# Two cross-attention layers on one core: steps cut into one-engine pieces, 125 contracted rows, a new order

## The chip, the core and the metric

The kernel runs on one core of one Trainium2 chip. The core has five engines with a queue each, which run side by side and meet through semaphores: TensorE (PE: matmuls into PSUM, with its weight loads shown apart as PEld), VectorE (DVE), ScalarE (ACT), GpSimd (POOL) and SyncE (SP, which here issues nearly all transfers). An engine takes its own instructions strictly in the order in which they are written. The metric is the device time of one execution in microseconds; the time of a kernel is the median of its runs.

## What is computed

x is 4 batches x 256 tokens x 160 features, the context 4 x 64 x 96. Two transformer layers run one after the other, each with self-attention, cross-attention to the context, and a gated feed-forward of width 640; 20 heads of 8 features. Layer 0 is plain float32. Layer 1 rounds q, k and v to 8 bits by one scale for the whole tensor, and rounds the softmax's weights too, by a scale that needs the largest weight of the whole tensor:

```python
h1 = _ln(x, n1_g, n1_b)                       # layer 0
x = _attn(h1, h1, q1, k1, v1, o1_w, o1_b, heads) + x
x = _attn(_ln(x, n2_g, n2_b), context, q2, k2, v2, o2_w, o2_b, heads) + x
x = (a * gelu(g)) @ ff_w2 + ff_b2 + x         # a, g = split(_ln(x) @ ff_w1 + ff_b1)

q, k, v = fq_sym(x @ Wq), fq_sym(ctx @ Wk), fq_sym(ctx @ Wv)   # layer 1, both attentions
w = softmax(q k^T * dh ** -0.5)
w = fq_zero(w)                                # round(w / delta), delta = max(w) / 255
out = w v
```

## The kernel before

The four attentions are numbered 0 to 3 (0 and 1 in layer 0, 2 and 3 in layer 1; even ones are self-attention). The batch's four sequences are the blocks b = 0 to 3. Nothing is written in a fixed order: `tasks()` lists every step (a stage, a key, the engines it uses with a time each, and what it waits for), `whole_plan()` walks them greedily, and picks at each turn the ready step with the lowest cost. The cost is a weighted wait of the engines (`WAITING`), less a part of the path behind the step (`PER_WAY`), less a number for its stage and attention (`ADVANTAGE`). Each engine's block then goes through this one plan and emits its own part of every step, so a step that has work on several engines stands at the same place in all their queues. PSUM's eight banks are given out by the same plan.

In layer 0, q and k are split into three bf16 parts (L1172 to L1330), written to memory (`sendq`, `sendk`) and fetched again with the parts of one head on 72 partitions (`fetchq`, `fetchk`: L808 and L822 by the profile's lines); SP waits for a write to land before it fetches. `score` contracts those 72 rows (L968) and VectorE takes the row's maximum from PSUM (L1441). `maxrow` turns the maxima, splits them in three and SP puts them into rows 72 to 74 of Q (L831). `exp` computes the scores again, transposed and with the maxima subtracted by those three rows against ones in K (L1005, 75 rows), and ScalarE exponentiates into E (L1213), a ring of eight slots of 128 x 512. `pv` sums with v (L1049, L1042), whose extra column of ones gives the sum. `out1`, `out2`, `out3` transpose, divide, and project; `norm` is a normalization whose reciprocal root is POOL's (L651, L652; `rstd`), its subtraction VectorE's (L1309) and its transposes TensorE's (L864, L865).

In layer 1 every attention has two passes. In the first, `score` contracts 8 rows (attention 2, L955) or 128 padded rows (attention 3, L970), `maxturn` turns the maxima into three rows, `exp` and `pv` sum the exponentials with a selector instead of v (selS, selX), `rows` brings the sums to Z, and `wmax` finds the largest weight. `lrow` writes maximum and log of the sum into the rows; the second pass then exponentiates to weights in units of delta, VectorE rounds each of them (L1465) from E into a second ring of eight, EB, and `pv` sums with the rounded v. An exponential of attention 2 is a step of two slots, its rounding part of the same step. `quant` finds a tensor's scale, `round` rounds q or k and `turn` transposes it.

Of the kernel before, what the change touches and what calls it, by code (L numbers as in the profile page):

```python
# [31 lines left out]
KP = 96  # L32
# [7 lines left out]
RING = 8  # L40

# [8 lines left out]
WAITING = {"PE": 1.5086, "ACT": 0.3333, "DVE": 0.413, "POOL": 0.0943, "SP": 0.0953}  # L50
PER_WAY = 0.0421
ADVANTAGE = {("band", 3): 11.4, ("columns", 0): 9.7, ("ctxk", 1): -1.4, ("ctxk", 3): 0.1, ("ctxv", 1): 0.2,
             ("ctxv", 3): -0.4, ("down", 0): 2.0, ("down", 1): -0.2, ("exp", 2): 1.1, ("fetchk", 0): 9.1,
             ("fetchk", 1): 13.7, ("fetchq", 0): 0.5, ("fetchq", 1): -0.4, ("gate", 0): -1.1, ("gate", 1): -0.3,
             ("gelu", 0): 1.7, ("gelu", 1): 4.9, ("load", 0): -5.1, ("load", 1): -1.4, ("load", 2): 6.9,
             ("load", 3): 1.0, ("load", 4): 4.8, ("lrow", 2): 2.3, ("lrow", 3): 6.4, ("mask", 3): -0.4,
             ("maxrow", 0): 0.1, ("maxrow", 2): -2.8, ("maxrow", 3): -1.0, ("maxturn", 2): 0.9, ("maxturn", 3): 1.8,
             ("norm", 2): -0.4, ("norm", 3): 0.9, ("norm", 4): -1.5, ("norm", 5): -0.4, ("out1", 1): 0.6,
             ("out1", 2): 0.1, ("out2", 0): -0.1, ("out2", 2): -0.2, ("out3", 0): 0.6, ("out3", 1): 0.3,
             ("out3", 2): -0.8, ("out3", 3): -0.9, ("projk", 0): 0.9, ("projq", 0): 0.4, ("projq", 1): 0.1,  # L60
             ("projq", 2): -2.2, ("projq", 3): -0.2, ("projv", 2): -1.1, ("pv", 0): -1.7, ("pv", 2): -0.1,
             ("pv", 3): -0.1, ("quant", 3): -11.3, ("quantv", 2): 7.8, ("quantv", 3): 9.0, ("round", 2): 0.3,
             ("round", 3): -2.6, ("rows", 2): -7.7, ("rows", 3): -2.0, ("rstd", 0): 4.2, ("rstd", 1): 13.3,
             ("rstd", 3): 2.5, ("rstd", 5): 1.1, ("score", 2): 0.4, ("score", 3): 1.2, ("sendk", 1): 1.0,
             ("sendq", 1): -1.0, ("turn", 3): -0.2, ("wmax", 2): -7.3, ("wmax", 3): -4.4}
# [3 lines left out]
def tasks():  # L69
# [109 lines left out]
    for a in (2, 3):  # L179
        def quant(w, *deps):  # L180
            add("quant", (a, w), [("DVE", 0.25, 0), ("PE", 0.3, 0), ("DVE", 0.8 if w != "q" else 1.5, 0)], *deps)
# [49 lines left out]
def whole_plan():  # L231
# [34 lines left out]
    def ring_free(key):  # L266
# [10 lines left out]
        for i in range(slots(key)):  # L277
            if n + i < RING:
                continue
# [1291 lines left out]
```

## Time and profile before

| | us |
|---|---|
| median of 3 runs | 639.11 |
| lowest, highest | 632.88, 639.74 |
| profiled execution, its time | 633.58 |
| profiled execution, its span | 631.8 |
| mean granted clock of TensorE | 0.792 of full |
| busy: PE, PEld | 491.0, 337.6 |
| busy: DVE, ACT, POOL | 349.5, 317.3, 59.5 |

The span is cut by stages roughly so: to 35 us loads and first projections, to 192 layer 0's attentions, to 292 its feed-forward and the next projections, to 306 quantization, to 407 the first pass of attention 2, to 480 its second, to 542 the first pass of attention 3, to 580 its second, then the last feed-forward. The granted clock is 1.00 at 2.4 GHz and 0.50 at 1.2 GHz; a number between is a mean over the stretch. In a timeline row the first number is the start, the second the time from the first start to the last end of the xN instructions, and the brackets hold the idle time ahead of them and who ended it.

### The profile page before, as it was taken

How to read it: one execution, taken by the hardware profiler on the slowest of the kernel's cores; microseconds unless marked ns; L12 is line 12 of the kernel's file. 1: busy time of each engine (PE TensorE's matmuls, PEld its weight loads, DVE VectorE, ACT ScalarE, POOL GpSimd, SP SyncE). 2: the span in 40 equal slices, each digit the busy share in tenths (PEclk: the TensorE clock that was granted, in tenths of full speed). 3: DMA queues.
4: the chain of work that ended last, by engine and by line, in shares of the span. 5: the costliest groups of instructions: out<-in, count | busy, mean ns of one | idle time of the engine just before them, and what ended most of it. 6: DMA issues, size and time to landing. Idle time of an engine off the chain costs nothing.

```text
span 631.8 us, 10689 instructions
## 1 busy us (share of the span) xinstructions
PE 491.0 (78%) x3929; PEld 337.6 (53%) x3929; DVE 349.5 (55%) x816; ACT 317.3 (50%) x635; POOL 59.5 (9%) x105
## 2 busy tenths in 40 slices
PE   5587979899989978696566887646777478579998
PEld 3344655655775766585332333214445466457787
DVE  6588358393635561535998560156666574455432
ACT  3300735507755645323205669887885237495321
POOL 5340000000103120201000000000001300001000
PEclk9765679869999998896755559756558769799999
DMA  3556260602020200011000000000000000000000
GB/s 90 110 121 159 66 126 21 134 21 68 4 63 22 54 12 2 1 27 52 1 0 2 1 1 1 2 1 1 2 1 0 2 3 1 1 1 2 10 11 21
DMA packets 17038, 19.23 MB, mean 30 GB/s; under 512 B 2156, under 2 KB 14796, under 8 KB 16988
## 3 DMA queue, kind: packets, MB, share of 16 engines
q1 hardware_dynamic: 16860, 18.56, 13.0%
q8 instruction: 32, 0.52, 0.4%
q14 instruction: 18, 0.15, 0.1%
q0 software_dynamic: 128, 0.00, 0.0%
HBM read 14.45 MB, written 3.85 MB: 29 GB/s over the span
## 4 chain that ended last, share of the span: by engine, by line
PE 33%; DVE 16%; ACT 8%; issue 5%; POOL 0%; ACTq 0%; DVEq 0%; POOLq 0%
ACT E L1213 6%; DVE k_rg L1434 6%; PE bank L1105 4%; PE bank L1106 4%; PE bank L931 4%; PE bank L1049 3%; PE bank L1117 3%; PE bank L1042 2%; PE bank L997 2%; PE bank L1074 2%; PE bank L1011 1%; DVE k_rg L1441 1%; PE bank L887 1%; DVE xn L1309 1%; PE bank L888 1%
## 5 line engine op out<-in xcount | busy, mean ns | idle before, releaser
L1213 ACT ACTIVATE E<-bank,qs 128x512 f32<-128x512 f32 x200 | 120.9, 727 | 24.0 <-PE bank L997 17.6
L1441 DVE TENSOR_REDUCE mx<-bank 128x2 f32<-128x512 f32 (+1 forms) x100 | 60.6, 678 | 11.3 <-PE bank L968 11.3
L1213 ACT ACTIVATE E<-bank 128x512 f32<-128x512 f32 x100 | 52.0, 612 | 14.3 <-PE bank L1005 12.2
L1465 DVE TENSOR_SCALAR kx_rg<-E 128x512 bf16<-128x512 f32 x100 | 42.6, 427 | 28.0 <-ACT E L1213 25.0
L651 POOL TENSOR_SCALAR ve<-mv 128x2 f32<-128x2 f32 x24 | 5.5, 228 | 511.2 <-DVE mv L1289 511.1
L1434 DVE TENSOR_REDUCE k_rg<-bank 128x2 f32<-128x512 f32 x80 | 48.5, 681 | 3.1 <-PE bank L955 2.9
L1105 PE MATMUL bank<-hA,F1A 128*128 128x256 f32 x160 | 48.9, 387 | 0.2 <-ACT hB L1163 0.2
L1106 PE MATMUL bank<-hB,F1B 96*128 96x256 f32 x160 | 48.6, 385 | 0.0
L1181 ACT COPY Q<-bank 128x768 bf16<-128x768 bf16 x28 | 22.4, 804 | 51.9 <-PE bank L931 51.9
L931 PE MATMUL bank<-identb,Q 128*128 128x128 bf16 x280 | 28.5, 279 | 23.4 <-DVE Q L1396 11.5
L968 PE MATMUL bank<-k_rg,Q 72*128 72x256 bf16 x160 | 34.3, 381 | 10.7 <-DMA Q<-q_parts 6.0
L931 PEld LDWEIGHTS bank<-identb,Q 128*128 128x128 bf16 x280 | 24.4, 129 | 29.2 <-issue 28.5
L1231 ACT COPY outT<-bank 128x256 f32<-128x256 f32 x80 | 28.4, 395 | 15.1 <-PE bank L1049 9.8
L1049 PE MATMUL bank<-E,selS 128*32 128x256 f32 x320 | 29.9, 507 | 6.0 <-ACT E L1213 5.6
L1106 PEld LDWEIGHTS bank<-hB,F1B 96*128 96x128 f32 x160 | 30.9, 193 | 4.7
L1538 DVE SCALAR_TENSOR_TENSOR k_rg<-bank,cols,k_rg 128x256 f32<-128x256 f32 x25 | 12.1, 484 | 38.2 <-ACT k_rg L1263 38.2
L1105 PEld LDWEIGHTS bank<-hA,F1A 128*128 128x128 f32 x160 | 29.9, 194 | 5.3 <-issue 1.2
L968 PEld LDWEIGHTS bank<-k_rg,Q 72*128 72x128 bf16 x160 | 18.6, 128 | 25.4 <-issue 11.7
L864 PE MATMUL bank<-ident,xn 128*128 128x128 f32 x48 | 13.5, 305 | 23.7 <-DVE xn L1309 23.7
L997 PE MATMUL bank<-Q 11*128 11x256 bf16 x320 | 28.1, 366 | 4.6 <-DVE k_rg L1434 2.4
L1172 ACT CAST k_rg<-bank 80x512 bf16<-80x512 f32 x13 | 7.6, 583 | 47.3 <-PE bank L877 46.8
L1263 ACT ACTIVATE k_rg<-bank,cols 128x256 f32<-128x256 f32 x25 | 11.8, 474 | 37.8 <-PE bank L1106 37.8
(199 smaller groups left out, 946.0 us busy)
## 6 DMA issues: line engine op xcount, KB each, us to landing
Q<-q_parts SPq DMA_DIRECT2D x24, 240.0 KB
q_parts<-k_rg SPq DMA_DIRECT2D x8, 240.0 KB, 2.9
k_rg<-k_parts SPq DMA_DIRECT2D x8, 160.0 KB
k_parts<-k_rg SPq DMA_DIRECT2D x5, 240.0 KB, 4.8
k_rg<-k_parts SPq DMA_DIRECT2D x4, 240.0 KB
k_rg<-k_parts SPq DMA_DIRECT2D x8, 80.0 KB
F1A<-in_L_xattn_ff_w SPq DMA_DIRECT2D x1, 640.0 KB, 7.2
F1A<-in_L_xattn_Wff SPq DMA_DIRECT2D x1, 640.0 KB, 4.4
```

Source lines behind the costliest of these rows:

```text
L931: last = turn(o[:, g, 128 * i:128 * i + 128], src.rearrange("p h c -> p (h c)"), identb[:, :])
L968: last = mm(p[:, w * j:w * j + w], Q[0:r, b, h, s], kt, start=True, stop=True)
L997: last = mm(ps[k][:, N * j:N * j + N], KT[r, b, g, 128 * j:128 * j + 128], QT[r, b, g, :], start=True, stop=True)
L1049: last = mm(p[32 * k:32 * k + 32, 0:N], lhs, src[:, ring[k], N * j:N * j + N], start=first and j == 0, stop=final and j == 1)
L1105: mm(p[:, o:o + N], F1A[:, 128 * c:128 * c + 128], hA[:, tok], start=True, stop=False)
L1106: last = mm(p[:, o:o + N], F1B[:, 128 * c:128 * c + 128], hB[:, tok], start=False, stop=True)
L1181: copy(flip_to(stage, key, 0), flipped(stage, key, 0)).then_inc(*done)
L1213: A(E[:, i % RING, :], bank(stage, key, k)[:, :], ACT.Exp, scale=SCALE if a < 2 else qs[:, a - 2, 8:9]).then_inc(*release(stage, key, k))
L1231: copy(outT[a % 2][:, g, :], bank(stage, key)[:, 0:N]).then_inc(*release(stage, key))
L1434: V.tensor_reduce(mz[:, 2 * b:2 * b + 2, 2 * u + k], bank(stage, key, k)[:, :].rearrange("p (f w) -> p f w", w=w), X, ALU.max, negate=True ...
L1441: V.tensor_reduce(dst, bank(stage, key)[:, :].rearrange("p (f w) -> p f w", w=w), X, ALU.max, negate=True).then_inc(*release(stage, key))
L1465: V.tensor_scalar(EB[:, r % RING, :], E[:, i % RING, :], MAGIC, -MAGIC, ALU.add, ALU.add).then_inc(rounded, 1)
```

## The change

1. Several steps are cut in two, with a counter each: `norm` into `xn` (VectorE) and `norm` (TensorE, ScalarE); `quant` into `peak` and `quant`; `wmax` into `zmin` and `wmax`; the split of the maxima or log sums into `parts`, ahead of `maxturn` and `lrow`; the rounding of an exponential into `even`, which may stand later than its exponential.
2. The first layer's scores contract 125 rows instead of 72, and its exponentials 128 instead of 75: the three rows of maxima move to rows 125 to 127, K is filled with ones on partitions 64 to 127, and Q with zeros there, by one fill of VectorE (block 0) and three of POOL, for which the fetches of q wait.
3. The planner's numbers are others, and so the order is.

```diff
+ROWS = 125
-WAITING = {"PE": 1.5086, "ACT": 0.3333, "DVE": 0.413, "POOL": 0.0943, "SP": 0.0953}
+WAITING = {"PE": 1.5733, "ACT": 0.2382, "DVE": 0.413, "POOL": 0.0719, "SP": 0.1333}
-ADVANTAGE = {("band", 3): 11.4, ("columns", 0): 9.7, ("ctxk", 1): -1.4, ("ctxk", 3): 0.1, ("ctxv", 1): 0.2,
+ADVANTAGE = {("band", 3): 7.0, ("columns", 0): 1.5, ("context", 0): 13.3, ("ctxk", 1): -1.4, ("ctxk", 3): -0.4,
...
-            add("exp", (a, rounds, b, u), [("PE", 0.23, 0), ("ACT", 1.16 if a == 2 else 0.58 if v else 0.5, 0)]
-                + ([("DVE", 0.68 if a == 2 else 0.34, -0.34 if a == 2 else 0)] if rounds else []), first, ("exp", (a, rounds, b, u - 1)),
+            add("exp", (a, rounds, b, u), [("PE", 0.23, 0), ("ACT", 1.16 if a == 2 else 0.58 if v else 0.5, 0)], first, ("exp", (a, rounds, b, u - 1)),
                 ("exp", (a, rounds, b - 1, n - 1)), ("context", 0))
+            if rounds:
+                add("even", (a, rounds, b, u), [("DVE", 0.68 if a == 2 else 0.34, 0)],
+                    ("exp", (a, rounds, b, u)), ("even", (a, rounds, b, u - 1)), ("even", (a, rounds, b - 1, n - 1)))
...
-        add("norm", (i, b), [("DVE", 0.5, 0), ("PE", 0.45, 0), ("ACT", 0.9, 0)], ("rstd", (i, b)), ("norm", (i, b - 1)))
+        add("xn", (i, b), [("DVE", 0.5, 0)], ("rstd", (i, b)))
+        add("norm", (i, b), [("PE", 0.45, 0), ("ACT", 0.9, 0)], ("xn", (i, b)), ("norm", (i, b - 1)))
...
-            add("maxturn", (a, b), [("DVE", 0.45, 0), ("PE", 0.6, 0), ("ACT", 0.83, -0.83 - HOP), ("DVE", 0.45, 0.38)],
-                ("score", (a, b, n - 1)), ("maxturn", (a, b - 1)))
+            add("parts", (a, False, b), [("DVE", 0.45, 0)], ("score", (a, b, n - 1)))
+            add("maxturn", (a, b), [("PE", 0.6, 0), ("ACT", 0.83, -0.83 - HOP), ("DVE", 0.45, 0.38)],
+                ("parts", (a, False, b)), ("maxturn", (a, b - 1)))
...
-            g.memset(KH[64:KP, 0, :, :].bitcast(F32), ONES2).then_inc(made_k, 1)
+            g.memset(KH[64:128, 0, :, :].bitcast(F32), ONES2).then_inc(made_k, 1)
...
             for k in rstds[2:B]:
                 rstd(*k)
+            for b in range(1, B):
+                g.memset(Q[64:128, b, :, :].bitcast(F32), 0.0).then_inc(made_q, 1)
+                pool.wait_ge(made_q, b)
...
                     sp.wait_ge(sent[0], on_way[0])
+                    sp.wait_ge(*((made_q, b) if b else (made_q0, 1)))
...
-                    r = 9 * DH
+                    r = ROWS
...
-                    r = slice(0, 9 * DH + 3)
+                    r = slice(0, ROWS + 3)
...
                         V.memset(V0[:, :, :, DH:DH + 1], 1.0).then_inc(made_v, 1)
+                        V.memset(Q[64:128, 0, :, :].bitcast(F32), 0.0).then_inc(made_q0, 1)
...
-                elif stage == "exp" and key[1]:
+                elif stage == "even":
                     for k in range(slots(key)):
-                        i, r = ex[stage, key] + k, rd_no[stage, key] + k
-                        drained(dve, stage, key, k)
+                        i, r = ex["exp", key] + k, rd_no[stage, key] + k
+                        drained(dve, "exp", key, k)
```

VectorE at the start, before: v_rg is v's array, BN is the variance, L1309 the normalization of a block, L1327 to L1330 the split of k or q of block 0.

```order
L1317 MEMSET v_rg 128x2560
L1318 MEMSET v_rg 128x80
L1288 BN_STATS st<-x 128x6
L1289 BN_AGGR mv<-st 128x2
L1288 BN_STATS st<-x 128x6
L1289 BN_AGGR mv<-st 128x2
L1327 TENSOR_TENSOR k_rg<-bank,k_rg 80x512
L1329 CAST k_rg<-k_rg 80x2x256
L1330 TENSOR_TENSOR k_rg<-k_rg 80x2x256
```

The same place now (lines of the changed kernel; L1331 is the normalization, L1350 to L1353 the split):

```order
L1339 MEMSET v_rg 128x2560
L1340 MEMSET v_rg 128x80
L1341 MEMSET Q 64x2560
L1310 BN_STATS st<-x 128x6
L1311 BN_AGGR mv<-st 128x2
L1310 BN_STATS st<-x 128x6
L1311 BN_AGGR mv<-st 128x2
L1331 TENSOR_SCALAR xn<-x,mv,rs 128x160 x2
L1350 TENSOR_TENSOR k_rg<-bank,k_rg 80x512
L1352 CAST k_rg<-k_rg 80x2x256
L1353 TENSOR_TENSOR k_rg<-k_rg 80x2x256
```

The fill of Q and the normalization of block 1, which waits for POOL, now stand ahead of the first split of k.

TensorE in attention 2's first pass, before: L955 the scores (four matmuls a unit), L931 transposes, L997 the exponentials' matmuls (four a unit), L1049 a group of sums.

```order
L955 MATMUL bank<-Q 128x256 x80
L931 MATMUL bank<-identb,Q 128x128 x10
L887 MATMUL bank<-WA,hA 128x160
L888 MATMUL bank<-WB,hB 128x160
L887 MATMUL bank<-WA,hA 128x160
L888 MATMUL bank<-WB,hB 128x160
L900 MATMUL bank<-WC,k_rg 128x160 x2
L931 MATMUL bank<-identb,Q 128x128 x10
L955 MATMUL bank<-Q 128x256 x12
L997 MATMUL bank<-Q 128x256 x16
L955 MATMUL bank<-Q 128x256 x24
L1049 MATMUL bank<-E,selS 32x256 x8
```

Now (L977 the scores, L953 transposes, L1019 the exponentials' matmuls, L1071 the sums):

```order
L977 MATMUL bank<-Q 128x256 x56
L953 MATMUL bank<-identb,Q 128x128 x10
L977 MATMUL bank<-Q 128x256 x8
L1019 MATMUL bank<-Q 128x256 x16
L977 MATMUL bank<-Q 128x256 x36
L953 MATMUL bank<-identb,Q 128x128 x10
L977 MATMUL bank<-Q 128x256 x8
L1071 MATMUL bank<-E,selS 32x256 x8
```

Block 0's maxima are turned after 14 units of scores instead of 20, its first four exponentials follow after 16 instead of 23, and the first group of sums after 27 instead of 29.

VectorE at the start of the rounded pass of attention 2, before: L1392 to L1396 split log sums (40 columns: block 0, 120: the other three), L1401 evicts a transpose, L1465 rounds, L1517 evicts an output.

```order
L1396 TENSOR_TENSOR Q<-k_rg,Q 128x40
L1401 COPY Q<-bank 128x512
L1465 TENSOR_SCALAR kx_rg<-E 128x512 x20
L1392 SCALAR_TENSOR_TENSOR Q<-k_rg,qs 128x120
L1393 TENSOR_TENSOR k_rg<-k_rg,Q 128x120
L1394 SCALAR_TENSOR_TENSOR k_rg<-k_rg,qs 128x120
L1395 CAST Q<-k_rg 128x120
L1396 TENSOR_TENSOR Q<-k_rg,Q 128x120
L1401 COPY Q<-bank 128x512 x2
L1465 TENSOR_SCALAR kx_rg<-E 128x512 x8
L1517 TENSOR_SCALAR at<-bank,qs 128x128 x2
```

Now (L1417 to L1421 the split, L1426 the eviction, L1490 the rounding, L1544 the output):

```order
L1417 SCALAR_TENSOR_TENSOR Q<-k_rg,qs 128x120
L1418 TENSOR_TENSOR k_rg<-k_rg,Q 128x120
L1419 SCALAR_TENSOR_TENSOR k_rg<-k_rg,qs 128x120
L1420 CAST Q<-k_rg 128x120
L1421 TENSOR_TENSOR Q<-k_rg,Q 128x120
L1360 TENSOR_REDUCE am<-k_rg 128x1
L1426 COPY Q<-bank 128x512
L1490 TENSOR_SCALAR kx_rg<-E 128x512 x6
L1426 COPY Q<-bank 128x512
L1490 TENSOR_SCALAR kx_rg<-E 128x512 x2
L1426 COPY Q<-bank 128x512 x2
L1490 TENSOR_SCALAR kx_rg<-E 128x512 x20
```

All log sums are split before the first eviction, the other evictions fall among the first block's roundings, and the later roundings stand in runs of 20 instead of 8 and 12.

## Rows read from the trace of the kernel before

**Rows 1.** The page: TensorE's busy time; TensorE's granted clock in 40 slices, in tenths.
```profile
PE 491.0 (78%) x3929; PEld 337.6 (53%) x3929; DVE 349.5 (55%) x816; ACT 317.3 (50%) x635; POOL 59.5 (9%) x105
...
PEclk9765679869999998896755559756558769799999
```

**Rows 2.** Windows of 10 and of 2 us: busy time of each engine, clock.
```profile
core 0: us, PE busy (x) PEld busy (x) DVE busy (x) ACT busy (x) POOL busy (x), PEclk, DMA share, GB/s
...
50.00:60.00 10.00, 8.95 (x39) 5.05 (x40) 8.33 (x16) 0.00 (x0) 0.00 (x0) 0.50 0.72 191
...
170.00:180.00 10.00, 10.00 (x59) 8.34 (x52) 2.20 (x4) 6.61 (x16) 0.00 (x0) 1.00 0.16 39
...
340.00:350.00 10.00, 8.28 (x76) 2.49 (x76) 8.39 (x15) 3.58 (x7) 0.00 (x0) 0.50 0.01 2
...
508.00:510.00 2.00, 2.00 (x46) 2.00 (x44) 2.00 (x5) 0.00 (x0) 0.00 (x0) 0.55 0.04 8
510.00:512.00 2.00, 0.92 (x23) 0.74 (x19) 2.00 (x5) 0.80 (x1) 0.00 (x0) 1.00 0.00 0
```

**Rows 3.** Timeline, layer two's first pass: start, us, engine, line, out<-in.
```profile
306.81 24.00 DVE L1434 TENSOR_REDUCE k_rg<-bank 128x2 f32<-128x512 f32 x40
...
336.05 4.74 ACT L1213 ACTIVATE E<-bank,qs 128x512 f32<-128x512 f32 x8
...
342.94 1.94 PE L1049 MATMUL bank<-E,selS 128*32 128x256 f32 x16
```

**Rows 4.** Timeline of the start: VectorE, the first k write, POOL.
```profile
5.42 0.63 DVE L1309 TENSOR_SCALAR xn<-x,mv,rs 128x160 f32<-128x160 f32 x2 [1.24 <-POOL rs L652]
...
11.47 2.19 DVE L1317 MEMSET v_rg<- 128x2560 f32 x1 [0.60 <-issue]
...
15.16 0.71 POOL L652 TENSOR_TENSOR rs<-ve,mhalf 128x2 f32<-128x2 f32 x1
...
16.48 0.33 SPq L787 DMA_DIRECT2D k_parts<-k_rg  x1
```

**Rows 5.** Timeline of TensorE and ScalarE in layer one; last row, layer two.
```profile
50.95 3.15 PE L968 MATMUL bank<-k_rg,Q 72*128 72x256 bf16 x14 [4.03 <-DMA Q<-q_parts]
...
61.02 1.14 PE L876 MATMUL bank<-hA,WA 128*80 128x256 f32 x2
...
68.50 1.94 PE L1049 MATMUL bank<-E,v_rg 128*32 128x256 f32 x16
...
71.01 2.06 ACT L1213 ACTIVATE E<-bank 128x512 f32<-128x512 f32 x4
...
78.44 1.07 PE L1049 MATMUL bank<-E,v_rg 128*32 128x256 f32 x16
...
88.34 3.15 PE L968 MATMUL bank<-k_rg,Q 72*128 72x256 bf16 x14 [3.88 <-DMA k_rg<-k_parts]
...
93.15 0.87 PE L1094 MATMUL bank<-WA,oA 128*128 128x160 f32 x2 [0.38 <-ACT oB L1252]
...
119.41 1.03 PE L1005 MATMUL bank<-Q,k_rg 75*128 75x256 bf16 x8 [1.84 <-DMA Q<-mr]
...
151.20 1.06 PE L1011 MATMUL bank<-Q,kx_rg 75*64 75x256 bf16 x16 [0.58 <-DMA Q<-mr]
...
531.60 1.04 PE L1011 MATMUL bank<-Q,k_rg 128*64 128x256 bf16 x16
```

**Rows 6.** Timeline, start of the rounded pass and a later block.
```profile
412.57 0.42 DVE L1401 COPY Q<-bank 128x512 bf16<-128x512 bf16 x1 [1.48 <-PE bank L931]
...
427.64 0.37 ACT L1231 COPY outT<-bank 128x256 f32<-128x256 f32 x1 [1.01 <-PE bank L1049]
...
428.83 0.68 DVE L1396 TENSOR_TENSOR Q<-k_rg,Q 128x120 bf16<-128x120 f32 x1
...
430.49 0.80 ACT L1181 COPY Q<-bank 128x768 bf16<-128x768 bf16 x1 [2.48 <-PE bank L931]
...
453.43 0.37 ACT L1231 COPY outT<-bank 128x256 f32<-128x256 f32 x1 [0.74 <-PE bank L1049]
```

More of the change, by code:

```diff
@@ L277, in ring_free, with even_free @@
         for i in range(slots(key)):
-            if n + i < RING:
-                continue
-            e = exps[n + i - RING]
-            user = ("exp", e) if e[1] else group(e)
-            if user not in done:
-                return None
-            at = max(at, done[user])
-            if e[1] and key[1] and len(rounds) + i >= RING:
-                if group(rounds[len(rounds) + i - RING]) not in done:
-                    return None
-                at = max(at, done[group(rounds[len(rounds) + i - RING])])
+            if n + i >= RING:
+                e = exps[n + i - RING]
+                user = ("even", e) if e[1] else group(e)
+                if user not in done:
+                    return None
+                at = max(at, done[user])
+        return at
+    def even_free(key):
+        at, n = 0.0, len(rounds)
+        for i in range(slots(key)):
+            if n + i >= RING:
+                if group(rounds[n + i - RING]) not in done:
+                    return None
+                at = max(at, done[group(rounds[n + i - RING])])
         return at
@@ L299, in whole_plan @@
                 continue
-            if stage == "exp":
-                r = ring_free(key)
+            if stage in ("exp", "even"):
+                r = ring_free(key) if stage == "exp" else even_free(key)
                 if r is None:
@@ L332, in whole_plan @@
             exps += [key] * slots(key)
-            if key[1]:
-                rounds += [key] * slots(key)
+        if stage == "even":
+            rounds += [key] * slots(key)
         if parts_of(t):
@@ L922, in _ @@
                     else:
-                        pe.wait_ge(parts_in, parts_no[stage, key] + 1)
+                        part = ("parts", (a, stage == "lrow", min(b, 1) if stage == "lrow" else b))
+                        pe.wait_ge(parts_in, parts_no[part] + (3 if stage == "lrow" and b else 1))
                     for k in range(2):
@@ L1023, in _ @@
                     if rnd:
-                        pe.wait_ge(rounded, rd_no["exp", units[-1]] + slots(key))
+                        pe.wait_ge(rounded, rd_no["even", units[-1]] + slots(key))
                     else:
@@ L1036, in _ @@
                     src = EB if rnd else E
-                    ring = [((rd_no if rnd else ex)["exp", u] + i) % RING for u in units for i in range(slots(key))]
+                    ring = [((rd_no["even", u] if rnd else ex["exp", u]) + i) % RING for u in units for i in range(slots(key))]
                     first, final = not sums or g == 0, not sums or g == G - 1
```

150 lines of the change are left out of this document (81 added, 69 removed).

## The prediction

> **What bounds the kernel now.** I read the page first. TensorE is busy 78% of the span, VectorE and ScalarE about half, and TensorE's granted clock is full in about half of the slices only [rows 1]. No engine is full throughout, so every stage has its own bound and the question is what each waits for. The windows give the clock. From 50 to 60 us TensorE is busy 8.95 us at a clock of 0.50, that is 1.2 GHz, and nearly all it runs there are first-layer scores that contract 72 rows; from 340 to 350 us it is at 0.50 too, with scores of 8 and 11 rows. Against that stand the last attention's scores, which contract 128 rows: at 508 to 510 us the clock stands at 0.55, on its way up, and at 510 to 512 at 1.00, which is 2.4 GHz [rows 2]. The groups by form then say what a stage costs elsewhere: VectorE takes a maximum every 0.60 us (40 reductions in 24.00 us [rows 3]), and eight exponentials of layer two take ScalarE 4.74 us, 0.59 each [rows 3].
>
> Then the timeline, stretch by stretch. At the start the work hangs on one chain of transfers: the first k write is issued at 16.48, and behind it and five more transfers that wait for one another the second block's scores start at 50.95, with 4.03 us of idle TensorE before them [rows 4, 5]. In layer one TensorE later waits 3.88 us for a k fetch and 1.84 us for the row of maxima [rows 5]. In layer two VectorE runs 40 reductions in a row from 306.81, and only then do exponentials start (336.05) and the first group of sums (342.94) [rows 3]. In the rounded pass ScalarE is the busiest engine and waits where the order makes it: 1.01 and 2.48 us at the end of the first block, 0.74 in a later one [rows 6].
>
> **The change part by part.**
>
> *More rows.* A matmul does not get longer: 16 matmuls of 75 rows took 1.06 us and 16 of 128 rows 1.04 us, same columns, full clock [rows 5]. The fills of k grow from 32 to 64 partitions at 2560 elements each, and a fill's time goes by its elements per partition, so nothing. New are four fills of Q. Three are POOL's, some 2.2 us each by VectorE's fill of the same length [rows 4], 6.7 us together; behind them in POOL's queue stand fills that nothing needs before the first attention's output, whose projection runs at 93.15 [rows 5], so they cost nothing; without that cover they would cost 6.7. The fourth is VectorE's, and it stands ahead of the first variance.
>
> *Start.* VectorE now does the Q fill, then the variance, then waits for POOL's reciprocal root and normalizes block 1, all ahead of the split of k on which the first write hangs. That is 2.2 for the fill, 1.3 for POOL (0.71 [rows 4] and the addition and hand-overs around it), 0.63 for the two normalizations [rows 4]: **+4.2 us** on the k write, and since every transfer behind it waits for the one ahead, on the scores of blocks 0 and 1 (55.1 instead of 50.95). The split of k for block 2 also goes ahead of the first 20 reductions; they then end near 54, still under the new arrival, so that costs nothing. Bounds: +2 if the transfers run faster later, +7 if the split's wait is not covered.
>
> *Order in layer one.* Between the last exponential of block 0 and the scores of block 2 the new order puts the context's k, its v, the output's transposes and eight exponentials, more than 8 us of work; the k fetch's wait of 3.88 should go, and most of the 1.84. I take **-4.5**, bounds 0 and -5.7.
>
> *Clock in layer one.* With 125 rows the scores look, for the clock, like the 128-row ones, or they do not. The trace has no 125-row matmul. Nearest are 72 rows, at half clock throughout, and 128 rows, at full clock by 510 us [rows 2]; 125 is by far nearer to 128, so I take the rise. Scores themselves gain nothing, VectorE sets their pace (0.60 per 512 columns, against 0.45 on TensorE even at half clock, 14 matmuls of 256 columns in 3.15 us [rows 5]). What gains is the work behind them. The q projection from 61.02 takes 3.5 us at half clock until the exponentials, 1.75 at full: -1.7. A group of sums took 1.94 at half and 1.07 at full; with 1.8 for the matmuls of its four exponentials it goes from 3.8 to ScalarE's 2.4 (2.06 for four, and a copy), twice: -2.8 [rows 5]. The output projection of block 0 (93.15) and three similar stretches at half clock give about -1 each. Sum -8.5 at most, 0 at least; I take **-7**. What hides the rest is ScalarE.
> The Trainium skill, page "TensorE: Matmul & The Clock Gate", says under "What's actually happening" that the clock follows how busy the array has been, and under "LDWEIGHTS (loading the stationary operand)" that the contraction's rows do not matter to time. The second agrees with the two rows of 16 matmuls; by the first, rows would not raise the clock and this term would be nothing, which is a rival below. The trace speaks against it: the engine was busy nine tenths from 50 to 60 us and stayed at half.
>
> *Layer two, first pass.* Block 0's maxima are now turned after four units of block 1, not after all ten. Exponentials can start near 323 instead of 336.05, but E holds eight slots, so four units, and the first sums stand behind 27 score units. TensorE can be four units ahead (eight banks), so VectorE must have done 23 units, 46 reductions at 0.60: 306.8 + 27.6 + 1.5 for the turns' evictions = 336, against 342.94 [rows 3]. Two more units remain to be done (1 us). What follows is TensorE's at half clock, as before: **-6**, bounds 0 (the stage ends by TensorE's work whatever its start) and -9.
>
> *Layer two, rounded pass.* Both splits of the log sums now stand ahead of the first turn's eviction, and the first exponential waits for it: five more operations, the last of them 0.68 and the others shorter or like it, and one maximum of 0.5, some 3.1 us; 1.48 of them lie under the wait for TensorE's turn [rows 6]: +1.7. In return the three other turns come inside block 0, and ScalarE's waits of 1.01 and 2.48 go: -3.1 with a shorter one. Rounding in runs of 20 behind the exponentials keeps later exponentials fed; of the wait of 0.74 in each of three blocks I take all: -2. Together **-3.4**, bounds +4 (see below) and -7.
>
> *The rest.* Normalizing apart from its transposes, the peaks apart from their scales, context v moved from the first pass of layer two to the start of the last attention, scores of its four blocks ahead of the first exponentials: each a microsecond one way or the other, none with a wait in the trace that it clearly removes. **-1**, bounds +3 and -4.
>
> Sum: +4.2 - 4.5 - 7 - 6 - 3.4 - 1 = -17.7. The profiled execution took 633.6 us (span 631.8), so 615.9. It was a quick one: the three runs' median is 639.1, 5.5 above it. I do not know which of the two levels new runs fall on, so I add half of that: **619 us**.
>
> **The rivals.**
> 1. *Rows don't raise the clock* (the page's rule). All but the -7 stands: 622.9, with half the distance 626. For it: a stretch of projections with full rows at 61 to 64.5 did not rise either; against it the 508 to 512 rows. 0.22.
> 2. *The start's delay stands and the early work buys nothing*: TensorE's work in layer one is what it is, fetches land late because everything is 4.2 later, and layer two's first pass ends by TensorE. Then +4.2 - 3.4 - 1 and -3 of the clock: 630, with half the distance 633; up to 637 with +7 at the start. For it: nearly full TensorE in 50 to 80. 0.14.
> 3. *The clock falls where it is full now.* From 100 to 240 us the page shows full clock in nearly every slice [rows 1], and TensorE is the bound there: from 170 to 180 us, in the feed-forward's gates, it is busy all 10.00 us at 1.00 [rows 2]. At half clock such a stretch takes twice the time. The new order has other gaps there; if the clock is lost for 25 us of that work, +25 against the rest's -10.7 without the gain of the clock in the scores: 648, and from 10.7 us of lost work on the change is slower than before. For it: the slices at 6 and 7 right behind that stretch, where TensorE has gaps [rows 1]; against: those gaps are waits for normalizations, and these come earlier in the new order. 0.12.
> My forecast (606 to 626) has the rest, 0.52.
>
> **How the numbers follow.** A change of 1% is 6.4 us, so 632.7 and 645.5 are the edges of what this kernel's runs can tell. The forecast and rival 1 lie under 632.7 whole, and of rival 2 a part: 0.76 faster. Rival 2's rest and a little of rival 3: 0.14 same. 0.10 slower. The low end adds the lower bounds of the two largest terms (-3 in layer two's first pass, -5 in the rounded pass and the rest) to the sum and takes the quick level: 607. The high end takes in rivals 1 and most of 2: 637. Outside are rival 3 and the tail below, 0.2 together.
>
> **What would show it.** The first k write near 20.7 instead of 16.48 and block 1's scores near 55; a granted clock above 0.9 by the end of block 1's scores; no wait of TensorE over 1 us for k at block 2; the first sums of layer two near 336 minus whatever was won before; eight exponentials every 4.74 us through the turn of the first rounded block. It would be wrong if the clock stays at 0.50 through the scores of blocks 0 and 1, if ScalarE waits in the rounded pass for slots that VectorE has not rounded since it stands at the output's evictions, or if the time from the last score of layer two to its last sum does not shrink.

## The result and the profile after

The changed kernel took 607.75 us (median of 4 runs, 606.91 to 611.8) beside 639.42 us for the kernel before: ratio 0.9542, 95% interval 0.9497 to 0.9588. In the run *again* below, the same kernel once more, it was 0.9555 (0.9515 to 0.9594). The forecast was 619 with a range of 607 to 637 and 0.76 on faster: the time is inside, 0.75 us above the low end. The profiled execution took 608.12 us, 25.5 under that of before.

The page of the changed kernel, span and engines, then two rows of the slices (to be read beside [rows 1]):

```profile
span 606.4 us, 10693 instructions
...
PE 475.2 (78%) x3929; PEld 317.9 (52%) x3929; DVE 354.9 (59%) x817; ACT 317.0 (52%) x635; POOL 65.6 (11%) x108
...
PE   3756786878898996888755899747898479689998
...
PEclk9775899999799999899955565775557869799999
```

TensorE has 16 us less of busy time for the same matmuls, so more of them ran at the higher clock; ScalarE has the same 317 us in a shorter span.

The start and layer one, from the timeline (start, us, engine, line, operation, what it waited for):

```profile
21.33 0.33 SPq L807 DMA_DIRECT2D k_parts<-k_rg  x1
...
31.57 4.63 DVE L1331 TENSOR_SCALAR xn<-x,mv,rs 128x160 f32<-128x160 f32 x2 [1.20 <-POOL rs L669]
31.60 6.79 POOL L693 MEMSET Q<- 64x2560 f32 x3
...
55.57 0.80 PE L990 MATMUL bank<-k_rg,Q 125*128 125x256 bf16 x3 [4.79 <-DMA Q<-q_parts]
...
95.31 0.60 PE L990 MATMUL bank<-k_rg,Q 125*128 125x256 bf16 x4 [2.67 <-DMA k_rg<-k_parts]
```

Against [rows 4, 5]: the first k write is 4.85 us later, block 1's scores 4.62, and the k fetch of block 2 is still waited for, 2.67 us in place of 3.88. Two things were not foreseen. Two normalizations beside POOL's fills of Q took 4.63 us, where [rows 4] had 0.63. And the scores of block 1 wait for q's transfer, not for k's.

Layer two's first pass and the first rounding, VectorE but for two rows of ScalarE and TensorE:

```profile
304.38 7.85 DVE L1459 TENSOR_REDUCE k_rg<-bank 128x2 f32<-128x512 f32 x13
...
323.18 4.73 ACT L1235 ACTIVATE E<-bank,qs 128x512 f32<-128x512 f32 x8 [2.37 <-PE bank L1019]
...
336.59 1.94 PE L1071 MATMUL bank<-E,selS 128*32 128x256 f32 x16
...
398.35 0.32 DVE L1497 TENSOR_REDUCE amr<-k_rg 128x1 f32<-128x160 f32 x1 [23.92 <-ACT k_rg L1256]
...
407.40 0.43 DVE L1490 TENSOR_SCALAR kx_rg<-E 128x512 bf16<-128x512 f32 x1 [1.59 <-ACT E L1235]
```

The rounded pass of the changed kernel by windows (busy us and count of PE, PEld, DVE, ACT, POOL, then granted clock, DMA share, GB/s), and ScalarE's waits in it (who <- whom: us in total, times, longest), first of the kernel before (414 to 477 us), then of the changed one (407 to 460 us):

```profile
430.00:440.00 10.00, 9.27 (x84) 4.61 (x80) 7.74 (x21) 10.00 (x22) 0.00 (x0) 0.50 0.00 1
440.00:450.00 10.00, 9.71 (x85) 4.74 (x84) 7.35 (x24) 10.00 (x22) 0.92 (x2) 0.50 0.01 2
```

```profile
ACT E L1213 <- PE bank L997: 3.4, 6, 1.0
ACT outT L1231 <- PE bank L1049: 3.0, 6, 1.0
ACT Q L1181 <- PE bank L931: 2.7, 2, 2.5
```

```profile
ACT E L1235 <- PE bank L1019: 2.7, 1, 2.7
```

ScalarE is busy 10.00 us of 10 in these windows and in the three others from 410 to 460 us: it is the bound there now, and its 9.1 us of waits are gone but for one ahead of the first exponential.

**How exact a trace is here.** Six experiments below and *again* have the changed kernel's order and code up to layer two's first maxima. In the eight traces these begin at 304.38, 304.93, 305.86, 306.85, 306.99, 308.42, 308.64 and 308.83 us, mean 306.9. So a single trace says nothing of 2 us in layer one, and the 2.4 us between the traces of before (306.81) and after are not a measurement of it. Layer two's first pass, from there to the minimum of its sums, is not exact either: in the eight traces that have it in one and the same new order it took 91.3 to 95.3 us. Its rounded pass repeats much better: from the first rounding to the end of the last it took 63.6 to 63.9 us in all four traces with the old order, and 54.3 to 54.4 in all eight with the new. Layer one is therefore judged by timed runs, layer two by stages, with that spread kept in mind.

### The profile page after: what moved, and what is told of

It reads as the page before. It is cut to its first block, busy times and chain, and to the rows that moved or that the text cites. A ratio compares the mean times of both kernels' runs of the same rounds, so it can differ in the third digit from the quotient of the medians.

```text
span 606.4 us, 10693 instructions
## 1 busy us (share of the span) xinstructions
PE 475.2 (78%) x3929; PEld 317.9 (52%) x3929; DVE 354.9 (59%) x817; ACT 317.0 (52%) x635; POOL 65.6 (11%) x108
## 4 chain that ended last, share of the span: by engine, by line
PE 28%; DVE 17%; ACT 9%; issue 5%; POOL 0%; ACTq 0%; DVEq 0%; POOLq 0%
ACT E L1235 6%; DVE k_rg L1459 6%; PE bank L1071 4%; PE bank L1128 4%; PE bank L1127 4%; PE bank L1139 3%; PE bank L1019 2%; DVE k_rg L1466 2%; PE bank L953 2%; PE bank L1064 1%; DVE k_rg L1398 1%; PE bank L1033 1%; ACT outT L1253 1%; DVE kx_rg L1490 1%; DVE Q L1399 1%
## 5 line engine op out<-in xcount | busy, mean ns | idle before, releaser
L1490 DVE TENSOR_SCALAR kx_rg<-E 128x512 bf16<-128x512 f32 x100 | 38.1, 422 | 15.9 <-ACT E L1235 9.4
L990 PE MATMUL bank<-k_rg,Q 125*128 125x256 bf16 x160 | 29.5, 321 | 17.1 <-DMA Q<-q_parts 6.5
L953 PE MATMUL bank<-identb,Q 128*128 128x128 bf16 x280 | 26.6, 264 | 18.2 <-DVE Q L1421 7.1
L1019 PE MATMUL bank<-Q 11*128 11x256 bf16 x320 | 31.7, 381 | 11.4 <-ACT E L1235 6.3
L1253 ACT COPY outT<-bank 128x256 f32<-128x256 f32 x80 | 29.8, 440 | 17.0 <-PE bank L1071 8.6
L1331 DVE TENSOR_SCALAR xn<-x,mv,rs 128x160 f32<-128x160 f32 x48 | 25.4, 571 | 19.3 <-POOL rs L669 19.3
L1071 PE MATMUL bank<-E,selS 128*32 128x256 f32 x320 | 32.7, 548 | 4.8 <-ACT E L1235 3.7
L953 PEld LDWEIGHTS bank<-identb,Q 128*128 128x128 bf16 x280 | 21.7, 119 | 24.0 <-issue 20.3
L1183 ACT ACTIVATE hA<-bank,cols 128x256 f32<-128x256 f32 x24 | 13.5, 562 | 38.0 <-PE bank L886 38.0
L977 PE MATMUL bank<-Q 8*128 8x256 bf16 x160 | 21.9, 380 | 14.1 <-DVE k_rg L1459 10.9
```

Source lines behind the costliest of these rows:

```text
L953: last = turn(o[:, g, 128 * i:128 * i + 128], src.rearrange("p h c -> p (h c)"), identb[:, :])
L990: last = mm(p[:, w * j:w * j + w], Q[0:r, b, h, s], kt, start=True, stop=True)
L1019: last = mm(ps[k][:, N * j:N * j + N], KT[r, b, g, 128 * j:128 * j + 128], QT[r, b, g, :], start=True, stop=True)
L1071: last = mm(p[32 * k:32 * k + 32, 0:N], lhs, src[:, ring[k], N * j:N * j + N], start=first and j == 0, stop=final and j == 1)
L1253: copy(outT[a % 2][:, g, :], bank(stage, key)[:, 0:N]).then_inc(*release(stage, key))
L1331: last = V.tensor_scalar(xn[:, tile, :], x[:, tile, :], mv[:, tile, 0:1], rs[:, tile:tile + 1], ALU.subtract, ALU.mult)
```

## The experiments

Each was timed against the kernel before on the same chip (*rows72*, *order0*, *order1*, *start* on one chip, *order2*, *turns2*, *order3*, *start2* on a second, the other four on a third). Times in us at 637 us for the kernel before come from ratios; a difference of two ratios has the root of the sum of their squared half intervals.

| run | what it is | ratio (95%) | first maxima, layer two | minimum of sums | first rounding | end of last rounding | scores, last attention | second minimum | first rounding | end of trace |
|---|---|---|---|---|---|---|---|---|---|---|
| (before) | | | 306.81 | 406.98 | 414.59 | 478.47 | 506.31 | 540.27 | 553.48 | 629.02 |
| order0 | old order, 125 rows | 0.9954 (0.9929 to 0.9980) | 307.76 | 407.37 | 414.98 | 478.76 | 507.88 | 540.62 | 553.84 | 629.28 |
| order1 | new order in layer one | 0.9917 (0.9880 to 0.9954) | 306.85 | 406.08 | 413.70 | 477.48 | 509.26 | 542.53 | 555.74 | 631.18 |
| order2 | and in the first pass | 0.9927 (0.9895 to 0.9960) | 305.86 | 404.64 | 412.24 | 475.84 | 507.42 | 540.18 | 553.40 | 629.34 |
| turns2 | order2, turns early | 0.9895 (0.9842 to 0.9947) | 308.83 | 407.66 | 416.61 | 478.58 | 510.30 | 543.56 | 556.77 | 632.31 |
| order3 | and in the rounded pass | 0.9676 (0.9630 to 0.9721) | 308.42 | 400.79 | 409.83 | 464.17 | 491.64 | 525.17 | 538.38 | 613.91 |
| (after) | all of it | 0.9542 (0.9497 to 0.9588) | 304.38 | 398.35 | 407.40 | 461.78 | 489.63 | 521.21 | 530.51 | 604.11 |
| again | the changed kernel | 0.9555 (0.9515 to 0.9594) | 308.64 | 399.92 | 408.98 | 463.36 | 491.29 | 521.99 | 531.29 | 604.88 |
| rows72 | new order, 72 rows | 0.9678 (0.9642 to 0.9714) | 311.99 | 405.14 | 414.21 | 468.64 | 496.25 | 526.96 | 536.27 | 609.39 |
| ctxback | context in first pass | 0.9549 (0.9507 to 0.9591) | 306.99 | 404.49 | 413.47 | 467.40 | 494.23 | 524.93 | 534.24 | 607.84 |
| lrow3 | turns ahead, last attention | 0.9607 (0.9571 to 0.9644) | 304.93 | 400.22 | 409.60 | 463.98 | 491.85 | 522.55 | 533.99 | 608.39 |
| start | early k write | 0.9521 (0.9481 to 0.9560) | 303.82 | 396.05 | 405.12 | 459.47 | 487.04 | 517.75 | 527.07 | 600.67 |
| start2 | early k and q writes | 0.9536 (0.9484 to 0.9587) | 306.10 | 400.71 | 410.07 | 464.50 | 492.40 | 523.10 | 532.40 | 606.02 |
| start3 | no fills of Q on POOL | 0.9512 (0.9479 to 0.9545) | 303.94 | 397.03 | 406.08 | 460.44 | 488.10 | 518.80 | 528.12 | 601.72 |

(The columns are times in the timeline: the starts of the first reduction of layer two's scores, of the reduction of Z to a minimum, of the first rounding, then the end of the last rounding of that pass, then starts again; the last one is that of the last addition to x.)

**Do the rows raise the clock?** *rows72* is the changed kernel with one number changed:

```diff
-ROWS = 125
+ROWS = 9 * DH
```

> The changed kernel, with its order and its fills, whose first-layer scores contract 72 rows again (the maxima's three rows stand at 72 to 74). Theory (rows raise the clock): the stretches at full clock before 110 us go, TensorE is busy some 10 us longer before the layer-two scores, and the kernel takes 4 to 8 us more than the changed one, 612 to 616 us. Rival (the clock rose for another reason, the new order, and rows buy nothing): clock and time stay, 607 to 609 us. A third way: the clock is lost, but the waits that ate its gain in the changed kernel give it back, so the time moves by less than 2 us.

Measured: 0.9678 against 0.9542, 8.7 us more, plus or minus 3.7 (7.8 against *again*). Windows of the changed kernel:

```profile
60.00:70.00 10.00, 7.21 (x44) 4.69 (x42) 9.65 (x19) 3.38 (x7) 0.00 (x0) 1.00 0.20 57
...
100.00:110.00 10.00, 8.17 (x41) 4.95 (x40) 9.19 (x18) 2.16 (x5) 0.00 (x0) 0.83 0.16 26
130.00:140.00 10.00, 6.93 (x45) 4.37 (x46) 9.90 (x22) 1.60 (x3) 0.93 (x2) 1.00 0.01 2
```

and of *rows72*:

```profile
60.00:70.00 10.00, 9.55 (x44) 5.92 (x42) 9.64 (x19) 2.52 (x5) 0.00 (x0) 0.72 0.18 50
...
100.00:110.00 10.00, 9.02 (x31) 5.50 (x32) 8.63 (x17) 1.59 (x3) 0.00 (x0) 0.50 0.06 12
130.00:140.00 10.00, 10.00 (x48) 7.46 (x46) 9.21 (x20) 1.22 (x3) 0.93 (x2) 0.53 0.01 2
```

From 130 to 140 us, in block 3's scores, TensorE is busy all 10.00 us near half clock with 72 rows and 6.93 us at full clock with 125, for 48 and 45 matmuls of the same program. In *again* the clock of that window is 0.83 with 7.14 us busy, so one window is not exact; from 35 to 300 us the mean is 0.92 and 0.90 in the two traces of the changed kernel against 0.85 in *rows72*, and TensorE is busy 213.46 and 215.18 us against 223.73. The first maxima of layer two stand at 311.99, 3.2 us behind the latest of the eight. The rival is out. (The number changes the scores from 125 to 72 rows and the exponentials from 128 to 75; which of the two matters more was not tested.) If busy is read as time, that goes against the Trainium skill's page "TensorE: Matmul & The Clock Gate", which under "What's actually happening" ties the clock to how busy the array has been: here the engine with the longer busy time has the lower clock.

*order0* asks the same in the old order:

```diff
-    plan = whole_plan()
+    plan = ORDER      # the order of the kernel before, each new piece where the whole step stood
```

> The changed kernel's code (125 rows, its fills, separate counters) in the order of the kernel before, each split step's pieces where the whole step stood. Theory: the rows alone give some -7 us and VectorE's fill of Q ahead of the first split of k takes 2.2, so 5 us under the kernel before, ratio 0.992. Rival (rows buy nothing without the order): 2 us over it, ratio 1.003.

Measured: -2.9 us, plus or minus 1.6; the theory had -5, the rival +2. It carries VectorE's fill of Q in the start as well (first k write at 19.43, 3 us late), so the rows are worth 3 to 6 us there, by how much of that delay reaches the end. The rival's +2 is excluded, and the theory's -5 lies just outside too. The mean clock from 35 to 300 us is 0.90, against 0.84 in the kernel before.

**Layer one's order.** *order1* takes `ORDER` from the changed kernel up to `score 2.0.0`, the rest as the kernel before has it.

> The changed kernel's order up to the first score of layer two, from there the order of the kernel before. By the two traces, in which the first maxima of layer two stand 2.4 us apart, this is 2.4 us under the kernel before, ratio 0.996; by the terms of the prediction (4.2 - 4.5 - 7) it is 7.3 under it, ratio 0.989. If the new order of layer one buys anything over the old with 125 rows, this kernel is under the one with the old order by as much.

Measured: -5.3 us against before, -2.4 plus or minus 2.9 against *order0*. The prediction's terms for the two differences were -2.6 (the rest of the start, +1.9, and -4.5) and -7.3 in all: both within their intervals. The second difference can't be told from nothing either; the trace's wait for k at block 2 stayed (3.19 us here, 2.67 in the changed kernel), so a part of the -4.5 is not where I saw it.

**The first pass.** *order2* goes on with the new order up to `zmin 2`.

> The changed kernel's order up to the minimum of layer two's sums, from there the order of the kernel before. Theory: the new order of the first pass saves 6 us over the kernel with the new order in layer one alone (ratio 0.9917), so 0.982. Rival (a part of the gain of layer one's clock only shows from here, or the first pass ends by TensorE's work): 0.988 or more.

Measured: +0.6 us against *order1*, plus or minus 3.1: the rival. Its timeline at the end of the pass shows why:

```profile
399.35 1.02 PE L1280 MATMUL bank<-pick,outT 128*128 128x20 f32 x4 [0.56 <-ACT outT L1448]
400.20 1.41 PE L1123 MATMUL bank<-WC,k_rg 96*128 96x160 f32 x4
...
401.40 2.34 PE L1129 MATMUL bank<-WC,ctxT 96*128 96x160 f32 x8
...
404.64 0.31 DVE L1699 TENSOR_REDUCE amr<-k_rg 128x1 f32<-128x160 f32 x1
```

Here the context's k and v projections of the last attention, which the new order does later and the old one inside this pass, came together ahead of the minimum, and that costs 4.3 us: from the end of the last sum to the minimum it is 5.85 us, and 1.55 in *order3*, which has them later. Without them the pass takes 92.4 us, with them 98.8, and 99.2 to 100.2 in the old order. So I put them back into the changed kernel.

```diff
 score2.1 6-9
+ctxk 3
...
 exp2.2 0-3
+ctxv 3.0
+ctxv 3.1
...
 parts 2.True.1
-ctxk 3
...
 peak 3.q
-ctxv 3.0
-ctxv 3.1
```

> The changed kernel with the context's k and v projections of the last attention put back into layer two's first pass, where they stood before (k behind the scores of block 1, v behind the first exponentials of block 2). In the run order2 they stood together at the end of the pass and took 3.9 us there. Theory A (the prediction's: the pass is 6 us shorter since the maxima are turned early): nothing to +1 us. Theory B (the pass is shorter because this work left it): +3 to +5 us, 611 to 613.

Measured: the pass takes 97.5 us instead of 91.3 to 95.3 (eight traces with the new order, mean 93.2), but the ratio is that of the changed kernel, 0.9549 against 0.9555, -0.4 us plus or minus 3.7. By the stage theory B holds: with this work in its old place the pass takes 97.5 us in the new order and 99.2 to 100.2 (mean 99.7) in the old one, so of the 6 us that it got shorter some 2 come from the early maxima and 4 are work that left it. That is one trace, and the eight are spread over 4 us, so neither part is exact. By the time the two can't be told apart. In the trace *ctxback* wins 1.6 us back later: 0.5 between first and last rounding (53.9 us against 54.4) and 1.1 from there to the last attention's scores. How much of the pass's 6 us the kernel really gained stays open: the interval allows nothing as well as 3 us for this work.

**The rounded pass.** The turns of the log sums and the lag (how far a group of sums stands behind the exponentials that it sums) were changed together, so *turns2* does the turns alone, on top of *order2*:

```diff
 parts 2.True.0
+parts 2.True.1
 lrow 2.0
 ...
 exp2R.0 6, even2R.0 6
+lrow 2.1
+lrow 2.2
 exp2R.0 7, even2R.0 7
+lrow 2.3
 ...
 exp2R.0 8-9, pv2R.0 3-4
-parts 2.True.1
-lrow 2.1
-lrow 2.2
...
-lrow 2.3
```

> As the run order2, but in layer two's rounded pass the split of the log sums of blocks 1 to 3 and the turns 1 to 3 stand where the changed kernel has them (behind the seventh and the eighth exponential of block 0); exponentials, roundings and sums keep the order of before. Theory: ScalarE's two waits of 2.7 us for these turns go and the first exponential is 1.4 later: 1 to 2 us under order2, and the period of a block of the rounded pass stays near 15.8 us. Rival (the turns were the whole of it): 8 us or more under order2.

> The changed kernel's order up to the scales of the last attention's k, from there the order of the kernel before. Theory: sums that stand three to four exponentials later let ScalarE run without a wait, a block takes 13.3 us instead of 15.8, and the kernel is 8 us under order2, 6 to 7 under turns2; ratio near 0.969. Rival: what was won in the rounded pass is lost in the turn to the last attention, which starts when VectorE's normalizations are done: 3 us or less under order2.

Measured: *turns2* -2.0 us against *order2*, plus or minus 3.9; *order3* -14.0 against *turns2*, plus or minus 4.4, of which some 4.3 are the context's projections. By stages: minimum to first rounding 7.6 us in the old order, 8.95 in *turns2*, 9.05 in *order3* and after, so the first exponential's delay is +1.4; first rounding to the end of the last 63.6 (*order2*), 62.0 and 54.3. The turns bring -1.6 there and the rest of the new order, the lag above all, -7.6. From the first exponential to the end of the last, ScalarE is busy 55.85 of 62.22 us in *turns2* and all 53.45 in *order3*: 6.4 us of the gain are idle time that went, and 2.4 are four copies that stand behind the last exponential now. Another 4.3 us lie between the last rounding and the last attention's scores (31.7 and 27.5); the kernel before has 27.8 there, so I don't put them down to the order (see the last section). ScalarE in *turns2*, windows and waits (416 to 477 us):

```profile
440.00:450.00 10.00, 7.06 (x60) 3.49 (x58) 7.17 (x19) 9.03 (x19) 1.00 (x2) 0.50 0.00 1
450.00:460.00 10.00, 6.42 (x66) 3.78 (x70) 6.36 (x17) 8.95 (x20) 0.14 (x1) 0.67 0.01 2
```

```profile
ACT E L1437 <- PE bank L1221: 4.9, 7, 2.3
ACT outT L1455 <- PE bank L1273: 3.8, 6, 1.0
```

With the turns early ScalarE still waits 8.7 us, seven times for a unit's scores and six for a sum it has to copy out. TensorE stands there in front of a group of sums whose last exponential is not yet rounded, and the matmuls of the next exponentials are queued behind. Its waits for roundings in the same stretch of *turns2*, and from 409 to 463 us of *order3*:

```profile
PE bank L1273 <- DVE kx_rg L1692: 12.9, 10, 2.7
```

```profile
PE bank L1272 <- DVE kx_rg L1691: 0.6, 2, 0.3
```

With sums two to four exponentials later, in *order3*, TensorE hardly waits for a rounding, ScalarE waits only ahead of the first exponential, and it is busy 10.00 in each window from 410 to 460 us. *order3* also moves outputs and normalizations of this pass, whose share was not taken apart.

**The last attention.** *lrow3* puts two turns back:

```diff
 lrow 3.1
+lrow 3.2
+lrow 3.3
 exp3R.0 0-4
 ...
 even3R.1 3-4
-lrow 3.2
-lrow 3.3
```

> The changed kernel with the last attention's third and fourth turn of the log sums put back ahead of its first rounded exponential. Theory: from the minimum to the first rounding it takes 13.2 us again instead of 9.3, half of which later waits take back, so +2 to +4 us. Rival (ScalarE's later work sets the end whatever the start of this pass): within 1 us of the changed kernel.

Measured: +3.3 us against *again*, plus or minus 3.4; in the trace, from minimum to end, 85.8 us instead of 82.9. Changed kernel, then *lrow3*:

```profile
521.21 0.32 DVE L1497 TENSOR_REDUCE amr<-k_rg 128x1 f32<-128x160 f32 x1 [8.50 <-ACT k_rg L1256]
...
530.51 0.43 DVE L1490 TENSOR_SCALAR kx_rg<-E 128x512 bf16<-128x512 f32 x1 [0.87 <-ACT E L1235]
```

```profile
522.55 0.32 DVE L1698 TENSOR_REDUCE amr<-k_rg 128x1 f32<-128x160 f32 x1 [8.50 <-ACT k_rg L1457]
...
533.99 0.43 DVE L1691 TENSOR_SCALAR kx_rg<-E 128x512 bf16<-128x512 f32 x1 [0.87 <-ACT E L1436]
```

I expected 13.2 us from minimum to first rounding again; it took 11.4. So 2.1 us of the 3.9 that the new order saves there are these two turns, and in the trace nothing takes them back; by the timed runs the 3.3 us are not clear of nothing. The rest of what the last attention and the feed-forward gained (*order3* to after: -8.5 us, plus or minus 4.1) was not taken apart. By the table it lies in three places: 2 to 3 us from the scores to the second minimum, 3.9 from there to the first rounding, 1.9 from there to the end.

**The start.** *start* moves VectorE's fill and block 1's normalization:

```diff
-                        V.memset(Q[64:128, 0, :, :].bitcast(F32), 0.0).then_inc(made_q0, 1)
...
                     V.tensor_tensor(o[:, :, 2, :], rest[:, :, :], o[:, :, 1, :], ALU.subtract).then_inc(parts, 1)
+                    if n == 0 and stage == "projk":
+                        V.memset(Q[64:128, 0, :, :].bitcast(F32), 0.0).then_inc(made_q0, 1)
```

> The changed kernel with VectorE's fill of Q and the two normalizations of block 1 moved behind the first split of k. Theory: the first k write goes out near 17 us instead of 21.33, every transfer behind it and the scores of blocks 0 and 1 come some 4 us sooner, and the kernel takes 603.5 us. Rival (the start's delay is hidden by a later wait, TensorE in layer one is bound by other things): the write is sooner and the time the same, 606 to 609.

Measured: the k write at 16.32, the scores of block 0 at 38.34 (39.11), of block 1 at 53.44 (55.57); -2.2 us against *again*, plus or minus 3.6. Five microseconds at the write are less than one at the scores, since q is late next:

```profile
20.87 0.48 PE L1086 MATMUL bank<-ident,xn 128*128 128x128 f32 x1 [8.88 <-DVE xn L1532]
...
27.94 0.31 SPq L1004 DMA_DIRECT2D q_parts<-k_rg  x1
```

TensorE waits 8.88 us for block 1's normalization, q's projection of block 0 is queued behind it, and the q write leaves at 27.94, 0.4 later than in the changed kernel. The forecast of 4 us is not confirmed and not excluded. *start2* takes the whole start of the kernel before, with q's projection ahead:

> The changed kernel with the start of the kernel before (its order up to the first score) and VectorE's fill of Q behind the first split of q. In the run start the first k write was 5.0 us sooner and the scores of block 0 only 0.8, because q's projection stands behind the normalization of block 1. Theory: with q's projection ahead of it, the first q write goes out near 21 instead of 27.9, the scores of blocks 0 and 1 start near 35 and 51, and the kernel takes 4 us less than the changed one, 603 to 604 us. Rival (layer one has slack behind its first scores, its later k fetches set its pace): the scores are sooner and the time is within 1.5 us of the changed kernel.

Measured: q's write at 20.92, but block 0's scores at 41.02, 1.9 *later*; time -1.2 us, plus or minus 4.1. What the remaining new order puts ahead of the first score is the normalization of block 3, and it ran beside POOL's three fills of Q and again took 4.63 us. *start3* therefore puts block 0's scores ahead of it, and moves the fills:

```diff
-            for b in range(1, B):
-                g.memset(Q[64:128, b, :, :].bitcast(F32), 0.0).then_inc(made_q, 1)
-                pool.wait_ge(made_q, b)
...
                         variance(2 * key[1] + k)
+                    if key[1] == 2:
+                        for b in range(1, B):
+                            V.memset(Q[64:128, b, :, :].bitcast(F32), 0.0).then_inc(made_q, 1)
+                            dve.wait_ge(made_q, b)
```

> The changed kernel with the start of the kernel before up to the last score of block 0, and with all fills of Q on VectorE: block 0's behind the first split of q, the other three behind the variances of block 2, where VectorE waits 5.8 us in the run start2; none on POOL. In the changed kernel two normalizations beside POOL's fills of Q took 4.63 us instead of 0.63. Theory: with no fill beside them they take 0.63, the scores of block 0 start near 36 instead of 39.1 and of 41.0 in the run start2, block 1's near 52, and the kernel takes 3 to 4 us less than the changed one, 604 us. Rival (layer one's later fetches set its pace): scores sooner, time within 1.5 us.

```profile
34.86 0.63 DVE L1533 TENSOR_SCALAR xn<-x,mv,rs 128x160 f32<-128x160 f32 x2
...
36.51 0.85 PE L1188 MATMUL bank<-k_rg,Q 125*128 125x256 bf16 x3
...
51.55 0.80 PE L1188 MATMUL bank<-k_rg,Q 125*128 125x256 bf16 x3 [1.00 <-DMA Q<-q_parts]
```

Measured: 0.63 for the two normalizations, scores at 36.51 and 51.55, 2.6 and 4.0 before the changed kernel's; -2.7 us against *again*, plus or minus 3.3. It has the lowest ratio of all, but the runs don't separate it from the changed kernel.

## Why the prediction was right, and where not

The direction and most of the mechanisms were right. That the time lies in the range is in part luck: it is 0.75 us inside the edge and 11 us under the forecast of 619. The steps that failed are the lag's term in the rounded pass and "the rest", both far too small, and with smaller weight the start's chain of transfers, POOL's fills and the reason given for the first pass.

- **Start, +4.2.** The k write was to be at 20.7 and came at 21.33; block 1's scores at 55.1, and came at 55.57. Both right. As a price it may be too large: winning 4.0 us there (*start3*) gives 2.7, plus or minus 3.3, and winning five on k alone gives 0.8 at the first scores. The sentence that each transfer waits for the one ahead was wrong; it is q's write that the scores wait for, and it hangs on VectorE's and TensorE's order, not on k's.
- **POOL's fills at nothing.** Wrong step. I looked at what stands behind them in POOL's queue, not at what runs beside them on VectorE: they cost a pair of normalizations 4 us and a cast 1.4. They did not hold up block 0's scores in the changed kernel, which were waiting for q's transfer at that time; in *start2* they set their start. What they cost the whole kernel was not measured by itself, since *start3* changes the order too.
- **Order in layer one, -4.5.** Measured with the rest of the start -2.4, forecast -2.6. The size fits, loosely; the named wait (3.88 us for k) only fell to 2.67 (2.4 to 3.2 in six other traces).
- **Clock, -7.** Right in mechanism and size: 8.7 plus or minus 3.7 in the new order, some 3 to 6 in the old. The clock was at 1.00 from 60 to 70 us, as asked (0.92 in *again*). The section "LDWEIGHTS (loading the stationary operand)" of the Trainium skill's page "TensorE: Matmul & The Clock Gate", which the prediction names, speaks of weight loads, while the two rows beside it are of matmuls. The traces agree for the loads too: those of 128 columns took 98 ns in the median with 72 rows (before) and with 125 (after).
- **First pass, -6.** The stage is 6.2 us shorter in the two traces, and that is luck: the step is wrong. First sums were to come 29.2 us after the first maxima and came after 32.2 (36.1 before); of these 3.9 us some 2 were left at the end of the pass. The other 4 are the context's projections; I had put v's among "the rest" at about nothing and had not named k's.
- **Rounded pass, -3.4.** Mis-sized: +1.4 for the first exponential (+1.7 forecast), -1.6 for the turns (-3.1), and -7.6 for the lag (with the outputs and normalizations that moved beside it), where I had -2. I priced the wait of one row, 0.74 [rows 6], three times. The list of ScalarE's waits over the whole pass had six for a sum (3.0 us) and six for scores (3.4 us), and small ones below the rows that I looked at; the two sums together are three times my term.
- **The rest, -1.** From *order3* to after -8.5 plus or minus 4.1, just outside my bounds of +3 and -4 (-7.7 plus or minus 3.8 with *again*, at their edge). Two turns of the last attention are 2 to 3 of it; the cause of the remainder stays open.
- **The sum** was -17.7 against the profiled execution; that came out at -25.5, and the timed runs at -29, since the trace of before is 3 to 6 us under its medians (637.0 to 639.4) and that of after is not. The forecast of 619 had added 2.75 us for such a distance. The two underestimated terms add up instead of cancelling. In the rounded pass ScalarE is the bound, so each wait that goes is time won; that a chain of hand-overs does the same in the last attention is inferred, not shown.
- **Rivals.** Rows without effect on the clock: excluded. The early work buys nothing: in part true, for the first pass. The clock falls where it was full: it didn't, it stands at 8 or 9 tenths in nearly every slice from 70 to 300 us.

## What to carry to other kernels

When one engine is to become the bound of a stage, add up all its waits in that stage, by what they wait for, instead of pricing the one that the timeline shows largest; that sum is what can be won there. Here it was reached by putting the sums, which wait for VectorE's roundings, a few steps later in TensorE's queue. A stage that gets shorter has perhaps only given work away: look which steps left it before the time is put down to what was reordered inside it, and measure it to the same instruction in both kernels. A fill costs what runs beside it too, so look at the other engine's rows in the same microseconds.

## What the runs showed of the hardware that I had not expected

- Some VectorE operations from SBUF to SBUF end only when POOL's fill beside them does. Two normalizations that take 0.63 us together took 4.63 beside fills of 2.23 us each (from 31.57 to 36.20, the second fill ending at 36.11), and 0.63 again without (*start3*); a cast of 0.42 took 1.84 beside the third. Reductions from PSUM kept their pace beside fills of POOL in the kernel before (12 in 7.27 us from 35.29, two fills of 2.37 us together from 36.65). The Trainium skill, page "SBUF — State Buffer", has this under "SBUF: two separate sides": VectorE and GpSimd share a pair of ports, which only some of VectorE's instructions take; it is locked for a whole instruction, and the one that comes second waits. The trace agrees on the wait; who came first it doesn't show, since each normalization's record starts 0.03 us ahead of the fill that it ends with. With that page the step on POOL's fills would not have stood at nothing.
- The clock does not rise at the same place in two executions of the same work. Among the last attention's projections *order1* (first row) and the kernel before (second row) do the same, and from the last rounding to the last attention's scores they differ by 3.9 us (31.8 against 27.8):

```profile
481.00:487.00 6.00, 5.53 (x34) 5.05 (x34) 2.86 (x11) 2.94 (x7) 0.00 (x0) 0.73 0.00 0
```

```profile
482.00:488.00 6.00, 4.53 (x34) 4.04 (x32) 3.32 (x12) 3.30 (x8) 0.93 (x2) 1.00 0.00 0
```

- The number of rows that a matmul contracts raised the granted clock at the same columns and less busy time (10.00 us busy at 0.53 with 72 rows, 6.93 at 1.00 and 7.14 at 0.83 with 125).
